# Where the last stores of h1 are awaited, and when the loads and the norm of h1 begin inside the second FFN

### What does this kernel compute?

```python
xn = layernorm(x)
# "attention" branch
h1 = xn + mamba2_mixer(rmsnorm(xn))
h  = rmsnorm(h1) * post_norm_w
a  = h1 + (silu(h @ gate_w.T) * (h @ up_w.T)) @ down_w.T            # FFN 1
# second branch, needs xn only
f  = (silu(xn @ w_gate.T / 127) * (xn @ w_up.T / 127)) @ (w_down.T / 127)   # FFN 2
out = x + a + f
```

### Which lines change?

The wait of SyncE for the last two stores of h1 moves from the end of the scan block to the head of SyncE's program in the FFN block, so that only SyncE stands still for it. SyncE then issues the load of the fourth group of activations and waits until four units are done (`f_u` at 4) before it loads h1 and x. VN, the unit from which on the norm is woven in, goes from 8 to 16 for TensorE, ScalarE and VectorE alike. The semaphores `s_st` are declared earlier for this. Nothing in GpSimd's program changes.

```diff
@@ -227,6 +227,7 @@
     p_rl, s_rl, s_hb = sem("p_rl"), [sem("s_rl0"), sem("s_rl1")], sem("s_hb")
+    s_st = [sem("s_st0"), sem("s_st1")]
     NWF = 12
@@ -969,7 +970,6 @@
-        s_st = [sem("s_st0"), sem("s_st1")]
@@ -1003,8 +1003,6 @@
                             e.dma_start(xn_t[q][:, :], x_own[ts(c + 1), :]).then_inc(s_xn[q], 16)
-                for q in range(2):
-                    e.wait_ge(s_st[q], 16 * (NCH // 2))
 
             @block.tensor
@@ -1328,7 +1326,7 @@
-    VN = 8
+    VN = 16
     U0 = (0, NU2 + NTIL)
@@ -1415,7 +1413,10 @@
         @block.sync
         def _(e):
+            for q in range(2):
+                e.wait_ge(s_st[q], 16 * (NCH // 2))
             ffn_x(e, xf_dram, 3, f_x2[3])
+            e.wait_ge(f_u, 4)
             for i in range(NTIL + 2):
```

### What does the profiler show before the change?

One profiled execution on the slowest core, in us unless ns is written; L12 is line 12 of the kernel. 1 busy time (PEld: TensorE's weight loads), 2 busy tenths in 40 slices (PEclk: granted clock), 3 DMA queues, 4 the chain that ended last, 5 costly groups with the idle time before them and its releaser, 6 DMA issues.

```text
span 1943.0 us, 25422 instructions; the slowest of 8 cores (1932.1 to 1943.0 us)
## 1 busy us (share of the span) xinstructions
PE 1719.0 (88%) x9461; PEld 825.9 (43%) x9540; DVE 879.3 (45%) x970; ACT 640.5 (33%) x835; POOL 421.2 (22%) x247
## 2 busy tenths in 40 slices
PE   1579887999965888888699997999999999999999
PEld 0335554444432444444244443444444444444443
DVE  2689866799824788887133331111111112221111
ACT  1343774666545555565133231110000111111000
POOL 6710573150423334343012220000000000000000
PEclk9989999999976999999899998999999999999999
DMA  9312230222463122222947769028226721211222
GB/s 182 129 64 89 88 131 33 32 35 71 98 184 119 66 79 69 87 78 79 210 108 195 196 210 157 5 40 216 100 106 125 114 33 21 34 17 41 108 109 98
DMA packets 91485, 192.25 MB, mean 99 GB/s; under 512 B 17300, under 2 KB 47124, under 8 KB 90100
## 3 DMA queue, kind: packets, MB, share of 16 engines
q1 hardware_dynamic: 40436, 136.15, 21.1%
q0 software_dynamic: 49264, 54.25, 18.0%
q10 hardware_dynamic: 1664, 0.20, 0.1%
HBM read 185.01 MB, written 50.73 MB: 121 GB/s over the span
## 4 chain that ended last, share of the span: by engine, by line
PE 42%; DMA 7%; POOL 1%; issue 0%; SPq 0%; DVE 0%; ACT 0%; DVEq 0%; POOLq 0%; ACTq 0%
PE P L1496 26%; PE P L1518 16%; DMA s_dram<-F_xp 4%; DMA F_w<-w_u 2%; DMA F_xp<-x_own 1%; POOL F_xp L1374 1%; DMA F_h1g<-h_dram 1%; SPq L1440 0%; DMA hnT_dram<-F_hnT 0%; POOL F_wd L1386 0%; DVE F_hnT L1572 0%; DVE F_h L1589 0%; PE PS L1470 0%; SPq L1433 0%; DVE F_io L1596 0%
## 5 line engine op out<-in xcount | busy, mean ns | idle before, releaser
L1496 PE MATMUL P<-F_x,F_w 128*128 128x512 bf16 (+1 forms) x2944 | 643.9, 381 | 32.8 <-PEq L977 17.9
L1496 PEld LDWEIGHTS P<-F_x,F_w 128*128 128x128 bf16 (+1 forms) x2944 | 288.4, 98 | 381.1 <-issue 43.3
L1589 DVE TENSOR_TENSOR F_h<-F_h,P 128x512 bf16<-128x512 bf16 (+1 forms) x184 | 126.5, 687 | 514.9 <-PE P L1496 471.4
L1550 ACT ACTIVATE F_h<-P 128x512 bf16<-128x512 f32 (+1 forms) x184 | 109.7, 596 | 656.7 <-PE P L1496 656.6
L1518 PE MATMUL P<-F_wd,F_h 128*128 128x512 bf16 x996 | 224.4, 379 | 1.7 <-issue 0.3
L1596 DVE SCALAR_TENSOR_TENSOR F_io<-P,F_io 128x1024 f32<-128x1024 f32 x32 | 39.2, 1225 | 282.9 <-PE P L1518 282.9
L1518 PEld LDWEIGHTS P<-F_wd,F_h 128*128 128x128 bf16 x1024 | 98.9, 98 | 123.8 <-issue 6.8
L1172 DVE TENSOR_TENSOR s_E<-s_E,s_G 128x512 bf16<-128x512 bf16 x128 | 117.5, 932 | 50.3 <-ACT s_E L1272 48.5
L1091 PE MATMUL P<-wout,s_ynT 128*128 128x512 bf16 x496 | 125.4, 381 | 8.1 <-DVE s_xn L1196 7.1
L598 DVE SCALAR_TENSOR_TENSOR acc<-xbc,c_convw,acc 128x1024 bf16<-128x1024 bf16 x108 | 130.6, 1277 | 0.0
L535 PE MATMUL P<-Wx,u_own 128*128 128x512 bf16 x501 | 113.3, 386 | 18.7 <-ACT zst L923 18.1
(11 more groups left out here) (184 smaller groups left out, 1842.7 us busy)
## 6 DMA issues: line engine op xcount, KB each, us to landing
stg<-x_own SPq DMA_DIRECT2D x32, 512.0 KB, 3.7
F_io<-s_dram SPq DMA_DIRECT2D x32, 512.0 KB, 3.5
F_w<-w_g POOLq DMA_DIRECT2D x10, 1024.0 KB, 18.0
F_w<-w_u POOLq DMA_DIRECT2D x10, 1024.0 KB, 24.7
stg<-x_pre SPq DMA_DIRECT2D x16, 512.0 KB, 4.8
Wx<-w_in POOLq DMA_DIRECT2D x8, 1024.0 KB, 16.5
sz_dram<-zst SPq DMA_DIRECT2D x32, 256.0 KB, 3.0
s_xn<-w_out POOLq DMA_DIRECT2D x16, 512.0 KB, 4.5
```

The lines of the kernel that those rows point to most:

```text
L1496: mm = e.matmul(pr[0:kw, ts(j, 512)], w[:, o:o + kw], xs, start=(dc == 0), stop=(dc == NDC - 1))
L1550: e.activation(Hh[0:kw, o:o + 512], pairs[u % 3][0:kw, 0:512], AF.Silu, scale=SCL if n == 0 else 1.0).then_inc(f_si, 1)
L1589: e.tensor_tensor(Hh[0:kw, o:o + 512], Hh[0:kw, o:o + 512], pairs[u % 3][0:kw, 512:1024], ALU.mult).then_inc(f_rel, 1)
```

### What were the times without the change?

| What | Value |
|---|---|
| median of 3 runs | 1949.01 us (1947.09 to 2036.66) |
| profiled execution, own time | 1944.65 us |
| its span on the slowest core (core 6) | 1943.0 us |
| spans of the cores | 1932.1 to 1943.0 us |
| TensorE busy | 1719.0 us, 88% of the span |
| VectorE / ScalarE / GpSimd busy | 879.3 / 640.5 / 421.2 us |
| the FFN matmul line L1496 | 2944 matmuls, 643.9 us |
| last scan block ends, FFN block begins | 954.2 us from the span's start |

### What did the forecast say?

TensorE was taken to bound the stretch at 3.45 us a unit, except at the edge and unit 64. Edge -9, unit 32 +9, eight units +28, stalls +1: 1949 + 29 = 1978, trimmed to 1976 us, 1958 to 1991 at 8 in 10.

### What happened to the run time?

The kernel now needs 1.8% more time.

The changed kernel took 1984.32 us (median; 1980.06 to 1987.06), beside 1948.91 us for the kernel before. The ratio is 1.0183 (95% interval 1.0169 to 1.0198): 35 us, or 1.8%, slower. In some executions the cores of one die run at a lower granted clock and take some per cent longer: the medians here are over all executions, the ratios over the others alone. The cores span 1968.8 to 1985.4 us, and core 2 ends last; in the trace of before it was core 6.

A forecast was written before the change was run, and what follows sets the result against it.

The forecast's parts named there:

- Step 1: Change from scan to FFN block: the 9.3 us h1 store wait goes, so the first unit starts about 9 us earlier.
- Step 2: Unit 32: group 2, issued after the fourth add, lands near 1070, unit ready near 1061; TensorE waits some 9 us.
- Step 3: Unit 64: norm ends eight units later (27.6 us), delaying group 4 behind it; +28 us in the sum.
- The eighth add: Ahead of unit 48: it and group 3 slip likewise, but their slack should about cover it.

### Why was the prediction right about the loss and wrong about the gain?

A unit here is 16 matmuls of FFN 2, 3.45 us; weight group g is first used by unit 16g. The edge is the change from the scan block to the FFN block.

**The main cause.** The norm of h1 begins eight units later, and GpSimd's program issues two weight groups of the other FFN only behind steps of that norm: group 2 behind the fourth add, and group 4 behind the last normed tile and the down weights. So TensorE waits 6.9 us at unit 32, where it waited for nothing, and 39.2 us at unit 64 instead of 11.8 (means over the cores). With VN raised from 8 to 16 alone, the kernel took 1980.45 us beside 1946.5, a ratio of 1.0177; the full change has 1.0183. With the full change but weight group 4 issued ahead of the norm's end and of the down weights, it took 1941.83 us, slightly less than the kernel before. So the loss is that of a load standing behind late work in one engine's fixed order, not of the late work.

**Step 1, the edge: "the first unit starts about 9 us earlier". Wrong.** The prediction saw SyncE stand 9.3 us for the last h1 store and 6.2 us for the block, and took the two as a sum in which the first could be removed and the second was a fixed cost. With the store wait moved and nothing else, the time was 1947.16 us beside 1946.5 (ratio 0.9995 to 1.0034), and SyncE stood 13.5 us for the block on the slowest core. With the full change and those loads issued behind the block instead, the DRAIN took 2.6 us and the block changed 2.2 us after the last matmul, but TensorE then waited 13.7 to 17.8 us for the same weights, and the time stayed where it was (1984.00 us). TensorE's gap at the edge is 16.4 us on average over the cores before and 16.0 after: the term is 0, not -9. The trace of the kernel before had it, in the block's own line: GpSimd's DRAIN starts at 920.2 and takes 33.7 us, while SyncE's starts at 947.9 and takes 7 ns.

**Step 2, unit 32: "TensorE waits some 9 us". Right in mechanism and nearly in size.** Group 2 stands behind the fourth add, the add behind a load, and the load behind the store of the first normed tile. Over the cores the wait was 5.9 to 8.4 us, 6.9 on average. With the full change but group 2 issued after the third add, which needs no normed tile, the wait vanished on all cores and the time was 1972.35 us. With the slower clock behind the wait, which the prediction did not have, it costs 9.4 us; that this comes so near the 9 is partly luck.

**Step 3, unit 64: eight units later, 28 us. Right.** Unit 64 waited 11.8 us on average before and 39.2 after, 27.4 more; eight units at 3.45 us are 27.6. From the last transpose to the start of unit 64 it took 47.6 us before and 47.9 after. The eighth add slipped too, and no core waited at unit 48, as forecast. Nothing behind unit 64 gave anything back: from its start to the end it took 742.9 us before and 743.7 after on the slowest cores.

**The sum.** With the measured terms: edge 0, unit 32 +9.4, unit 64 +27.4, together +37 where +35 were measured. The forecast had -9 + 9 + 28 + 1 = +29, less 2 us for loads that would land faster with the side work spread out. They did not: from the last issue of group 4 to the start of unit 64 it took 41.1 us before and 41.3 after. The 8 us between the 1976 us forecast and the 1984 us measured are about the gain at the edge that was not there.

**The wait for four units** before the loads of h1 and x was taken as free, and was. It starts these loads 17 us after the block (975.8 against 959.0 us), but SyncE then stands 49 us for the first transposed tile anyway; without it, with VN 16 and the store wait in its old place, the ratio was the same within its interval.

What could be moved has a bound. The page "DMA: Bandwidth & Descriptors" of the Trainium skill (SWDGE vs HWDGE vs iDMA) says that a load that casts has to be issued from GpSimd. In every trace here the weight loads, which for FFN 2 turn int32 into bf16, are GpSimd's, in one program with the adds; no run here issued them from another engine.

### What carries over to other kernels?

Before a wait at the end of a block is moved, look at when every engine's DRAIN of that block ends, above all that of the engine with loads in flight; only the one that ends last holds the others: here 33.7 us of DRAIN on GpSimd hid the 9.3 us of the store. Where an engine issues loads in the same program as side work, the side work's lateness becomes the loads' lateness: follow each load back through that program, and move the load ahead of the side work before moving the side work. Once a load is late by more than its slack, every further microsecond of lateness costs one: eight units later cost 27.4 us at unit 64, where TensorE already waited 11.8, and 6.9 us at unit 32, where it had waited for nothing.

### What did the runs show of the hardware that was not expected?

- GpSimd's DRAIN at the end of a block does not end before the loads it has issued have landed: over all cores and traces it took 27.3 to 35.0 us with eight loads of 256 KB in flight, and 2.6 us with none. SyncE's took 93 to 130 ns with a store of h1 that it had issued still under way (in the changed kernel the store was issued at 941.6 us and took 8.9 us to land, and the DRAIN began at 942.0), and 7 ns where that store had been awaited.
- A stop of 8.3 us of TensorE costs more than itself: the granted clock, 1.00 before, was 0.50 for the first 2.9 us behind it and 0.71 for the next 2.9. The 48 matmuls behind such a stop (5.9 to 8.4 us over the cores) took 12.9 us on average, some 2.5 more than three units at 3.45 us.
